# Four graph layers on eight cores: the last three items written out in an order of their own, with banks and operations moved for the last two

## The chip, the cores and the metric

The kernel runs on the eight cores of one Trainium2 chip. Each core works on an eighth of the graphs, with no exchange between cores. The time is that of the slowest core in device microseconds (us): the median of three runs before the change is 393.42 us (392.88 to 394.09).

## The reference

Input `x` is 128 graphs x 64 tokens x 384, `adj` is 128 x 64 x 64. Four layers follow each other, each with a residual and a layer norm around it:

```
x = layernorm(x + DiGCN(x, adj))        # two passes
x = layernorm(x + attention1(x, adj))   # 12 heads, projected
x = layernorm(x + attention2(x, adj))   # 12 heads, masked by adj
x = layernorm(x + relational(x, adj))   # two passes
```

The change lies in the last layer. For each of its two passes it computes, with h the pass's input:

```
u      = (h (h Wleft)^T on and above the diagonal, h (h Wright)^T below) / sqrt(384)
d      = exp(u) * adj
ctx    = (d / (rowsum(d) + 1e-10)) @ (h Wlin + b)
h      = relu((ctx - mean) / (std(ctx, ddof=1) + 1e-3) * a + b2)
```

Behind the second pass stands the outer norm: z = x + h, out = (z - mean(z)) / sqrt(var(z) + 1e-5).

## The kernel before, in words

A core has 16 graphs, handled as 8 pairs of 128 rows (PAIRS = 8). The work is cut into items: item n is pair n % 8 in pass n // 8. There are six passes in three stages of 16 items (RUN = 16): items 0 to 15 are DIGCN, 16 to 31 ATTN, 32 to 47 REL. LAST is item 47, so the last three items are 45, 46 and 47. Items 40 to 47 (pass 5) end with the residual and the outer norm.

There is no scheduler: each engine has its own program, written as steps, and `over_steps` calls the bodies of the three stages once for each step. `item(k)` is the item that entered its stage k steps ago. An engine does its instructions in the order in which they are written, and waits at semaphores. Where one waits, everything written behind it on that engine waits too. Matrix products run as three products of split operands (high and low parts, L483), to keep fp32 accuracy.

An item of stage REL passes through these pieces:

- TensorE: `transpose_x`; feature products for a pair of items (`feature_major`, 27 matmuls of 128x256 per matrix, into PSUM banks 3 to 5); `product` (u, L763); `value` (h Wlin, nine matmuls into bank 6); `transpose_delta` (L541, bank 2); `context` (L566, bank 1).
- ScalarE: `m_kept`, the copy of a feature product (L1013), `exponentials` (L868), the copy of the transposed d (L998), the copy of the value product (L1025), and `finish`, the last output (L851, scale and shift per row).
- VectorE (DVE): logits (L1375, L1381), mask and row sum (L1079, L1080), guard (L1095), statistics and mean of the context (L1112, L1118), `centre` (L1123), then `scale_and_offset` (L1132), `residual` (L1141), `z_statistics` and `z_aggregate` (L1146, L1152); these last four are called normalisation in what follows.
- GpSimd (POOL): masks of the item (L1634, L1637; u is multiplied by them), bias of the value product (L1622), `ctx_scale` (four operations on 128x1, L1518 to L1527: the row's factor from variance and row sum), `z_scale` (three operations, L1489 to L1495: factor and shift of the outer norm).
- SyncE: loads of adjacency rows, and the store of an output once it is ready.

In step s of the stage, the item entering is s, its pair's features are made at s+2 and s+3, the value product and masks at s+3, product, logits and context at s+4, `ctx_scale` at s+5, normalisation, `z_scale` and the output at s+6. For the last item the kernel before already has its own rules: its product, logits, exponential and value product come a step early.

## Time and profile before

| | |
|---|---|
| runs of the kernel | median 393.42 us (392.88 to 394.09) |
| the profiled execution | 394.87 us, its span on core 2 393.1 us |
| spans of the eight cores | 390.3 to 393.1 us |
| granted TensorE clock, mean of a core | 0.981 to 0.988 |
| busy: PE, PEld, DVE, ACT, POOL | 91%, 81%, 69%, 53%, 55% of the span |

The span runs from the first to the last instruction of the slowest core; the rest of the execution's time lies around it. PE stands for TensorE's matmuls, PEld for its weight loads, ACT for ScalarE. Times in the rows are microseconds from the span's start, unless marked ns. Busy shares are means over the whole; the change is at the end, where they differ.

### The profile page before, as it was taken

To read this page: it belongs to the slowest core of one execution; us is meant where nothing else is said; L and a number is where in the kernel's file an instruction comes from. 1 tells how busy PE (TensorE), PEld (TensorE's weight loads), DVE (VectorE), ACT (ScalarE), POOL (GpSimd) and SP (SyncE) were. 2 spreads that over 40 slices of the span, in tenths; PEclk is the share of its full clock that TensorE was granted. 3 is DMA by queue.
4 is the path that set the end of the run, shared out by engine and by line. 5 is a ranking of instruction groups with operands and counts; after the bars stand their busy time and mean duration, and the time that the engine had idled before them with its cause. 6 is when DMAs were issued, how large, how long until landed. Compare 5 with 4: busy or idle time off the path is not lost.

```text
span 393.1 us, 9369 instructions; the slowest of 8 cores (390.3 to 393.1 us)
## 1 busy us (share of the span) xinstructions
PE 358.6 (91%) x3206; PEld 318.9 (81%) x3206; DVE 270.6 (69%) x738; ACT 209.9 (53%) x464; POOL 215.2 (55%) x413
## 2 busy tenths in 40 slices
PE   8878899998999988999999999888999999999950
PEld 4767788896888878999999998877889898898930
DVE  3537789689998977977776777556356574647684
ACT  3734756575664654454547565554474645344322
POOL 7044645447566353444445566557556464657775
PEclk9989999999999999999999999999999999999995
DMA  7960403303202113112121211333022000001102
GB/s 186 231 183 40 110 5 80 112 3 109 64 8 63 27 26 86 27 44 86 27 86 26 86 27 28 97 92 96 3 74 67 17 8 13 8 14 49 36 21 80
DMA packets 21119, 24.04 MB, mean 61 GB/s; under 512 B 11344, under 2 KB 18000, under 8 KB 21072
## 3 DMA queue, kind: packets, MB, share of 16 engines
q1 hardware_dynamic: 21072, 23.44, 22.3%
q8 instruction: 26, 0.43, 0.5%
q14 instruction: 21, 0.17, 0.1%
HBM read 18.62 MB, written 1.57 MB: 51 GB/s over the span
## 4 chain that ended last, share of the span: by engine, by line
PE 68%; DVE 12%; issue 7%; POOL 6%; ACT 4%; DMA 1%; SPq 0%; DVEq 0%; POOLq 0%; ACTq 0%
PE bank L483 46%; PE bank L562 3%; PE bank L763 3%; PE bank L694 3%; PE bank L677 3%; PE bank L517 3%; PE bank L566 3%; DVE w_lo L1057 2%; PE bank L649 2%; POOL attn_work L1535 2%; DMA w_raw<-in_weights 1%; DVE denom L1091 1%; DVE stats L1112 1%; ACT hidden_or_k L963 1%; DVE zstats L1146 1%
## 5 line engine op out<-in xcount | busy, mean ns | idle before, releaser
L483 PE MATMUL bank<-w_hi,xt_hi 128*128 128x384 f32 x240 | 87.3, 364 | 1.0 <-DVE w_lo L1064 0.7
L483 PE MATMUL bank<-xt_hi,w_hi 128*128 128x256 f32 x288 | 82.8, 288 | 0.0
L483 PE MATMUL bank<-w_hi,xt_lo 128*128 128x384 f32 x240 | 81.0, 338 | 0.0
L483 PE MATMUL bank<-w_lo,xt_hi 128*128 128x384 f32 x240 | 80.9, 337 | 0.0
L483 PE MATMUL bank<-xt_lo,w_hi 128*128 128x256 f32 x288 | 79.8, 277 | 0.0
L483 PE MATMUL bank<-xt_hi,w_lo 128*128 128x256 f32 x288 | 79.7, 277 | 0.0
L1535 POOL TENSOR_TENSOR attn_work<-attn_work,vec 128x384 f32<-128x384 f32 x32 | 34.3, 1095 | 47.3 <-ACT attn_work L879 47.3
L1049 DVE TENSOR_TENSOR xt_lo<-bank,xt_hi 128x384 fp32r<-128x384 f32 x48 | 26.5, 552 | 47.3 <-ACT whole_inputs L816 37.4
L483 PEld LDWEIGHTS bank<-xt_hi,w_hi 128*128 128x128 f32 x288 | 54.1, 188 | 3.2 <-issue 3.1
L483 PEld LDWEIGHTS bank<-xt_lo,w_hi 128*128 128x128 f32 x288 | 54.1, 188 | 0.0
L483 PEld LDWEIGHTS bank<-xt_hi,w_lo 128*128 128x128 f32 x288 | 54.1, 188 | 0.0
L483 PEld LDWEIGHTS bank<-w_hi,xt_hi 128*128 128x128 f32 x240 | 45.5, 190 | 5.4 <-issue 3.0
L483 PEld LDWEIGHTS bank<-w_lo,xt_hi 128*128 128x128 f32 x240 | 45.7, 190 | 0.0
L483 PEld LDWEIGHTS bank<-w_hi,xt_lo 128*128 128x128 f32 x240 | 45.4, 189 | 0.0
L1588 POOL TENSOR_TENSOR attn_work<-attn_work,top 128x384 f32<-128x384 f32 x32 | 26.6, 831 | 24.6 <-DVE top L1295 22.8
L879 ACT ACTIVATE attn_work<-bank 64x384 f32<-64x384 f32 x64 | 31.0, 485 | 14.2 <-PE bank L483 9.3
L936 ACT ACTIVATE attn_work<-attn_work 128x384 f32<-128x384 f32 x32 | 16.7, 524 | 34.7 <-POOL attn_work L1588 34.7
L1622 POOL TENSOR_TENSOR graph_work<-graph_work,vec 128x384 f32<-128x384 f32 x16 | 16.0, 1002 | 31.0 <-ACT graph_work L1025 31.0
L811 ACT ACTIVATE xt_hi<-bank 128x384 fp32r<-128x384 f32 x48 | 23.4, 490 | 15.4 <-PE bank L517 14.9
L1489 POOL TENSOR_SCALAR zln<-zmv 128x1 f32<-128x1 f32 x32 | 8.1, 252 | 42.3 <-DVE zmv L1152 41.2
L851 ACT ACTIVATE normed<-z,zln 128x384 f32<-128x384 f32 x31 | 22.0, 710 | 16.9 <-POOL zln L1495 16.8
L1057 DVE TENSOR_TENSOR w_lo<-w_raw,w_hi 128x384 fp32r<-128x384 f32 x48 | 30.8, 682 | 0.0
(138 smaller groups left out, 771.0 us busy)
## 6 DMA issues: line engine op xcount, KB each, us to landing
w_raw<-in_weights SPq DMA_DIRECT2D x18, 576.0 KB, 4.2
v_in<-v_kept_tile SPq DMA_DIRECT2D x64, 49.5 KB, 2.0
vec<-in_vectors SPq DMA_DIRECT2D x6, 288.0 KB, 5.0
normed<-in_x SPq DMA_DIRECT2D x8, 192.0 KB, 9.9
edges<-in_adj SPq DMA_DIRECT2D x48, 32.0 KB, 1.8
out<-normed SPq DMA_DIRECT2D x8, 192.0 KB, 1.9
vec<-in_vectors SPq DMA_DIRECT2D x2, 480.0 KB, 6.1
vec<-in_vectors SPq DMA_DIRECT2D x4, 192.0 KB, 6.6
```

Of the source, the lines that this page charges most:

```text
L483: last = nc.tensor.matmul(outp, l(c), r(c), start=(c == 0 and k == 0), stop=(c == C - 1 and k == 2))
L517: last = nc.tensor.transpose(turned(n)[:, c * P:(c + 1) * P], source(n)[:, c * P:(c + 1) * P], ident[:, :])
L562: last = nc.tensor.matmul(bank[halves[g], ctx_bank(n), 0:D], delta2[:, b, halves[g]], values[:, b, g * D:(g + 1) * D], start=True, stop=True)
L811: nc.scalar.activation(xt_hi[:, n % 4].rearrange("p c i -> p (c i)"), turned(n), ACT.Copy).then_inc(xt_hi_ready.sem, 1)
L851: nc.scalar.activation(target(n), z_of(n), ACT.Identity, bias=zln[:, n % 2, 2:3], scale=zln[:, n % 2, 1:2]).then_inc(fin_ready.sem, 1)
L879: last = nc.scalar.activation(values[to, n % 2, g * D:(g + 1) * D], bank[halves[g], side_bank(n, m), 0:D], ACT.Copy)
L936: nc.scalar.activation(probs[:, 2 * first:2 * end], shifted[:, 2 * first:2 * end], ACT.Exp, scale=SCALE[n // PAIRS]).then_inc(probs_ready[ ...
L1049: nc.vector.tensor_tensor(xt_lo[:, n % 4].rearrange("p c i -> p (c i)"), turned(n), xt_hi[:, n % 4].rearrange("p c i -> p (c i)").bitcast( ...
L1057: nc.vector.tensor_tensor(w_lo[:, w, c], w_raw[:, m % RAW, c], w_hi[:, w, c].bitcast(fp32), ALU.subtract).then_inc(weights_lo, 1)
L1535: nc.gpsimd.tensor_tensor(both, both, vec[:, n // PAIRS % 2, g], ALU.add).then_inc(sides_kept[g].sem, 1)
L1588: nc.gpsimd.tensor_tensor(shifted[:, slots], scores[:, slots], top[:, n % 2, slots].unsqueeze(2).broadcast_to([P, count, N]), ALU.subtract ...
L1622: nc.gpsimd.tensor_tensor(lin_values[:, n % 2], lin_values[:, n % 2], vec[:, n // PAIRS % 2, 0], ALU.add).then_inc(lin_kept.sem, 1)
```

## The change

LAG of stage REL goes from 6 to 5: in all steps up to 16, normalisation and output of an item come one step earlier, and POOL makes `ctx_scale` in the step of the item's statistics, behind `z_scale` and the bias. `ctx_scale` has three operations instead of four (constants are folded into the guard and the sum). Steps 17 and 18 are written out on each engine, and there is no step 19 or later. In step 17, PE's second feature product is split, with a transposition between, and the value product of item 46 moves to step 18. In step 18 both products come first, then the value products of 46 and 47 (47 into bank 3), and item 47's context goes to bank 7. Item 47's value product is copied and biased by DVE; the last part of its row factor and its output (`finish_last`) are on DVE too.

```
-    LAG = {DIGCN: 4, ATTN: 7, REL: 6}
+    LAG = {DIGCN: 4, ATTN: 7, REL: 5}
...
+        LAST_CTX_BANK, LAST_LIN_BANK = 7, 3
...
```

On TensorE (`features` is the feature product, cut into chunks):

```
+                def end(s):
+
+                    if s == RUN + 1:
+                        product(LAST - 2)
+                        features(LAST - 1, 1, range(C - 1))
+                        transpose_delta(LAST - 2)
+                        features(LAST - 1, 1, (C - 1,))
+                        context(LAST - 2)
+                    elif s == RUN + 2:
+                        product(LAST - 1)
+                        product(LAST)
+                        value(LAST - 1, 0, lin_bank(LAST - 1))
+                        transpose_delta(LAST - 1)
+                        value(LAST, 0, lin_bank(LAST))
+                        context(LAST - 1)
+                        transpose_delta(LAST)
+                        context(LAST)
...
```

On ScalarE (`keep_features` and `keep_lin` copy the feature and the value product):

```
+                    if s == RUN + 1:
+                        exponentials(LAST - 2)
+                        take_delta_t(LAST - 2)
+                        keep_features(LAST - 1, 1)
+                        finish(LAST - 3)
+                    elif s == RUN + 2:
+                        exponentials(LAST - 1)
+                        exponentials(LAST)
+                        keep_lin(LAST - 1)
+                        take_delta_t(LAST - 1)
+                        take_delta_t(LAST)
+                        finish(LAST - 2)
+                        finish(LAST - 1)
...
```

On VectorE (`guard` adds 1e-10 to the row sum):

```
+            def scale_of_last():
+
+
+                b = LAST % 2
+                dve.wait_ge(*ln_root.upto(LAST))
+                dve.wait_ge(*denom_ready.upto(LAST))
+                nc.vector.tensor_scalar(ln[:, b, 2:3], ln[:, b, 1:2], (float(D) / (D - 1)) ** 0.5, denom[:, b],
+                                        ALU.mult, ALU.add).then_inc(ln_sum.sem, 1)
+                dve.wait_ge(*ln_sum.upto(LAST))
+                nc.vector.reciprocal(ln[:, b, 6:7], ln[:, b, 2:3]).then_inc(last_scale, 1)
...
+            def finish_last(n):
+                dve.wait_ge(*zln_scale.upto(n))
+                dve.wait_ge(*z_mean.upto(n))
+                nc.vector.tensor_scalar(target(n), z_of(n), zmv[:, n % 2, 0:1], zln[:, n % 2, 1:2],
+                                        ALU.subtract, ALU.mult).then_inc(last_ready, 1)
...
+                def keep_lin(n):
+
+                    dve.wait_ge(*value_ready[0].upto(n))
+                    dve.wait_ge(*ctx_ready.upto(n - 2))
+                    nc.vector.tensor_tensor(lin_values[:, n % 2], bank[:, lin_bank(n), 0:D], layer_vector(n, 0), ALU.add
+                                            ).then_inc(last_lin_kept, 1)
+
+                def normalise(n):
+                    scale_and_offset(n)
+                    residual(n)
+                    z_statistics(n)
+                    z_aggregate(n)
...
+                    if s == RUN + 1:
+                        take_logits(LAST - 2)
+                        mask(LAST - 2)
+                        guard(LAST - 2)
+                        normalise(LAST - 3)
+                        take_context(LAST - 2)
+                    elif s == RUN + 2:
+                        take_logits(LAST - 1)
+                        mask(LAST - 1)
+                        guard(LAST - 1)
+                        take_logits(LAST)
+                        mask(LAST)
+                        guard(LAST)
+                        normalise(LAST - 2)
+                        keep_lin(LAST)
+                        ctx_statistics(LAST - 1)
+                        ctx_aggregate(LAST - 1)
+                        ctx_statistics(LAST)
+                        ctx_aggregate(LAST)
+                        centre(LAST - 1)
+                        centre(LAST)
+                        scale_and_offset(LAST - 1)
+                        residual(LAST - 1)
+                        scale_and_offset(LAST)
+                        z_statistics(LAST - 1)
+                        residual(LAST)
+                        z_aggregate(LAST - 1)
+                        z_statistics(LAST)
+                        z_aggregate(LAST)
+                        finish_last(LAST)
...
```

On GpSimd:

```
-                    nc.gpsimd.tensor_scalar(at[0], var, float(D) / (D - 1), None, ALU.mult
-                                            ).then_inc(ln_step[0].sem, 1)
-                    pool.wait_ge(*ln_step[0].upto(n))
-                    nc.gpsimd.tensor_tensor(at[1], at[0], plus_half[:, :], ALU.pow).then_inc(ln_step[1].sem, 1)
...
+                    nc.gpsimd.tensor_tensor(at[1], var, plus_half[:, :], ALU.pow).then_inc(ln_root.sem, 1)
+                    if n == LAST:
+                        return
...
+                    if s == RUN + 1:
+                        make_masks(LAST - 1)
+                        z_scale(LAST - 3)
+                        ctx_scale(LAST - 2)
+                    elif s == RUN + 2:
+                        make_masks(LAST)
+                        z_scale(LAST - 2)
+                        add_bias(LAST - 1)
+                        ctx_scale(LAST - 1)
+                        ctx_scale(LAST)
+                        z_scale(LAST - 1)
+                        z_scale(LAST)
```

The first place is POOL's queue near the end of the program, before the change, from the bias of value 46 over the masks of 47, `ctx_scale` 45 and the bias of value 47 to `ctx_scale` 46 (rows of `graph_work<-graph_work,vec` are biases, of `edges` masks, of `ln` the context's scale):

```order
350 L1622 TENSOR_TENSOR graph_work<-graph_work,vec 128x384
351 L1634 TENSOR_TENSOR graph_work<-edges,triangle 128x64
352 L1637 TENSOR_TENSOR graph_work<-edges_t,triangle 128x64
353 L1518 TENSOR_SCALAR ln<-mv 128x1
354 L1521 TENSOR_TENSOR ln<-ln,plus_half 128x1
355 L1524 TENSOR_SCALAR ln<-denom,ln 128x1
356 L1527 TENSOR_TENSOR ln<-ln,minus_one 128x1
357 L1622 TENSOR_TENSOR graph_work<-graph_work,vec 128x384
358 L1518 TENSOR_SCALAR ln<-mv 128x1
359 L1521 TENSOR_TENSOR ln<-ln,plus_half 128x1
360 L1524 TENSOR_SCALAR ln<-denom,ln 128x1
361 L1527 TENSOR_TENSOR ln<-ln,minus_one 128x1
```

Here both biases stand ahead of every `z_scale` of items 44 to 47, and the masks of 47 ahead of `ctx_scale` 45. The same place with the change, from `ctx_scale` 45 over the masks of 47, `z_scale` 45 (rows of `zln`) and the bias of value 46 to `ctx_scale` 46:

```order
340 L1637 TENSOR_TENSOR ln<-mv,plus_half 128x1
341 L1642 TENSOR_SCALAR ln<-ln,denom 128x1
342 L1645 TENSOR_TENSOR ln<-ln,minus_one 128x1
343 L1749 TENSOR_TENSOR graph_work<-edges,triangle 128x64
344 L1752 TENSOR_TENSOR graph_work<-edges_t,triangle 128x64
345 L1608 TENSOR_SCALAR zln<-zmv 128x1
346 L1611 TENSOR_TENSOR zln<-zln,minus_half 128x1
347 L1614 TENSOR_SCALAR zln<-zmv,zln 128x1
348 L1740 TENSOR_TENSOR graph_work<-graph_work,vec 128x384
349 L1637 TENSOR_TENSOR ln<-mv,plus_half 128x1
350 L1642 TENSOR_SCALAR ln<-ln,denom 128x1
351 L1645 TENSOR_TENSOR ln<-ln,minus_one 128x1
```

The masks of 47 moved behind `ctx_scale` 45, the bias of value 46 behind `z_scale` 45, and the bias of value 47 left the engine.

The second place is DVE's queue, before the change, from the logits of 47 (first two rows) to `centre` 46; L1132 and L1141 are of item 44 here, the guard is that of 46:

```order
680 L1375 TENSOR_TENSOR graph_work<-bank,graph_work 128x128
681 L1381 TENSOR_TENSOR graph_work<-graph_work 128x64
682 L1132 SCALAR_TENSOR_TENSOR y_b<-y,ln,vec 128x384
683 L1079 TENSOR_TENSOR graph_work<-graph_work,edges 128x64
684 L1080 ISA graph_work,dsum<-graph_work,edges 128x64
685 L1080 ISA dsum 128x1
686 L1095 TENSOR_SCALAR denom<-dsum 128x1
687 L1141 SCALAR_TENSOR_TENSOR z<-y_b,normed 128x384
688 L1112 BN_STATS stats<-bank 128x6
689 L1118 BN_AGGR mv<-stats 128x2
690 L1123 SCALAR_TENSOR_TENSOR y<-bank,mv,vec 128x384
```

Normalisation of 44 lies around the mask of 47, and the context of 46 follows. The same with the change, from the logits of 47 to the statistics of 46; the four rows from L1206 to L1226 are normalisation 45:

```order
685 L1455 TENSOR_TENSOR graph_work<-bank,graph_work 128x128
686 L1461 TENSOR_TENSOR graph_work<-graph_work 128x64
687 L1138 TENSOR_TENSOR graph_work<-graph_work,edges 128x64
688 L1139 ISA graph_work,dsum<-graph_work,edges 128x64
689 L1139 ISA dsum 128x1
690 L1154 TENSOR_SCALAR denom<-dsum 128x1
691 L1206 SCALAR_TENSOR_TENSOR y_b<-y,ln,vec 128x384
692 L1215 SCALAR_TENSOR_TENSOR z<-y_b,normed 128x384
693 L1220 BN_STATS zstats<-z 128x6
694 L1226 BN_AGGR zmv<-zstats 128x2
695 L1473 TENSOR_TENSOR graph_work<-bank,vec 128x384
696 L1171 BN_STATS stats<-bank 128x6
```

Normalisation 45, whole, and the bias of value 47 now stand between the guard of 47 and the statistics of 46.

## Rows read from the trace of the kernel before

**Rows 1.** The page: busy us, share of the span, instructions; chain that ended last.
```profile
PE 358.6 (91%) x3206; PEld 318.9 (81%) x3206; DVE 270.6 (69%) x738; ACT 209.9 (53%) x464; POOL 215.2 (55%) x413
...
PE 68%; DVE 12%; issue 7%; POOL 6%; ACT 4%; DMA 1%; SPq 0%; DVEq 0%; POOLq 0%; ACTq 0%
```

**Rows 2.** Busy time of each engine by stretch, granted clock, DMA: step 16, the tail.
```profile
362.03:368.43 6.40, 6.40 (x52) 5.68 (x52) 4.02 (x14) 2.47 (x6) 4.88 (x11) 1.00 0.13 41
...
381.30:393.10 11.80, 0.00 (x0) 0.00 (x0) 6.36 (x16) 2.83 (x4) 7.35 (x17) 0.52 0.18 67
```

**Rows 3.** The chain in order of time: start us, us, what.
```profile
371.82 1.57 PE bank L483 x9
...
374.04 1.46 PE bank L763 x24
...
390.06 0.71 ACT normed L851
```

**Rows 4.** Timeline of ACT: start us, us, instruction [idle before, releaser].
```profile
371.80 0.81 ACT L1013 ACTIVATE m_kept<-bank 128x768 f32<-128x768 f32 x1 [1.95 <-PE bank L483]
...
377.87 0.49 ACT L1025 ACTIVATE graph_work<-bank 128x384 f32<-128x384 f32 x1
378.96 0.45 ACT L998 ACTIVATE graph_work<-bank 64x64 f32<-64x64 f32 x2 [0.60 <-PE bank L541]
```

**Rows 5.** Timeline of DVE: an earlier step's split, then items 45 and 46.
```profile
360.73 0.56 DVE L1049 TENSOR_TENSOR xt_lo<-bank,xt_hi 128x384 fp32r<-128x384 f32 x1 [1.65 <-ACT whole_inputs L816]
...
374.07 0.57 DVE L1112 BATCH_NORM_STATS2 stats<-bank 128x6 f32<-128x384 f32 x1 [1.85 <-PE bank L566]
374.67 0.18 DVE L1118 BATCH_NORM_AGGREGATE mv<-stats 128x2 f32<-128x6 f32 x1
374.89 0.62 DVE L1123 SCALAR_TENSOR_TENSOR y<-bank,mv,vec 128x384 f32<-128x384 f32 x1
375.42 0.28 DVE L1375 TENSOR_TENSOR graph_work<-bank,graph_work 128x128 f32<-128x128 f32 x1
...
376.57 0.08 DVE L1080 DVE_READ_ACCUMULATOR2_ANT dsum<- 128x1 f32 x1
```

**Rows 6.** Timeline of POOL: z-scale, masks, three operations of a context scale, bias.
```profile
372.31 0.23 POOL L1489 TENSOR_SCALAR zln<-zmv 128x1 f32<-128x1 f32 x1 [0.49 <-DVE zmv L1152]
...
373.29 0.26 POOL L1495 TENSOR_SCALAR zln<-zmv,zln 128x1 f32<-128x1 f32 x1
...
374.95 0.33 POOL L1634 TENSOR_TENSOR graph_work<-edges,triangle 128x64 f32<-128x64 f32 x1
...
375.97 0.57 POOL L1521 TENSOR_TENSOR ln<-ln,plus_half 128x1 f32<-128x1 f32 x1
...
376.99 0.55 POOL L1527 TENSOR_TENSOR ln<-ln,minus_one 128x1 f32<-128x1 f32 x1
378.44 0.99 POOL L1622 TENSOR_TENSOR graph_work<-graph_work,vec 128x384 f32<-128x384 f32 x1 [0.90 <-ACT graph_work L1025]
```

**Rows 7.** Timeline of PE: contexts 46 and 47, and the transposition between them.
```profile
377.90 0.91 PE L566 MATMUL bank<-graph_work 128*128 128x384 f32 x2 [0.54 <-ACT graph_work L998]
378.65 0.27 PE L541 MATMUL bank<-ident,graph_work 128*128 128x128 f32 x1
380.38 0.88 PE L566 MATMUL bank<-graph_work 128*128 128x384 f32 x2 [1.47 <-DVE y L1123]
```

**Rows 8.** Timeline of DVE: first and last operation of one item's normalisation (four operations).
```profile
384.08 0.60 DVE L1132 SCALAR_TENSOR_TENSOR y_b<-y,ln,vec 128x384 f32<-128x384 f32 x1
...
385.90 0.18 DVE L1152 BATCH_NORM_AGGREGATE zmv<-zstats 128x2 f32<-128x6 f32 x1
```

**Rows 9.** Groups of DVE instructions by line and form: busy us, mean ns.
```profile
L1095 DVE TENSOR_SCALAR denom<-dsum 128x1 f32<-128x1 f32 x16 | 2.3, 147 | 0.1
```

**Rows 10.** Core 0: its clock in one microsecond, and its timeline of PE there.
```profile
378.00:379.00 1.00, 1.00 (x2) 0.00 (x0) 0.55 (x2) 0.00 (x0) 0.83 (x3) 0.50 0.00 0
...
377.39 1.62 PE L566 MATMUL bank<-graph_work 128*128 128x384 f32 x2 [1.47 <-DVE y L1123]
```

More of the change, by code:

```diff
@@ L765, in product, with features @@
                     last.then_inc(u_ready.sem, 1)
-                def body(s, item):
-                    n = item(4)
-                    if n is not None and n != LAST:
-                        product(n)
-                    if item(3) == LAST:
-                        product(LAST)
-                    m, first = batch_at(s, item)
-                    if first is not None:
+                def features(first, m, chunks=range(C)):
+                    if 0 in chunks:
                         pe.wait_ge(*xt_lo_ready.upto(first + 1))
@@ L784, in body @@
                             pe.wait_ge(*qk_kept[1].upto(first - 1))
-                        feature_major(TWO_AT[m], first, m).then_inc(m_ready[m].sem, 2)
-                    if item(3) == LAST:
-                        value(LAST, 0, LIN_BANK)
+                    last = feature_major(TWO_AT[m], first, m, chunks)
+                    if C - 1 in chunks:
+                        last.then_inc(m_ready[m].sem, 2)
+                def end(s):
[14 more added lines that the diff above has]
+                        context(LAST)
+                def body(s, item):
+                    if s > RUN:
+                        return end(s)
+                    n = item(4)
+                    if n is not None:
+                        product(n)
+                    m, first = batch_at(s, item)
+                    if first is not None:
+                        features(first, m)
                     if n is not None:
@@ L791, in body @@
                         transpose_x(item(0))
-                    if item(3) is not None and item(3) != LAST:
+                    if item(3) is not None:
                         if item(3) % PAIRS == 0:
                             weights_split(item(3) // PAIRS, 2)
-                        value(item(3), 0, LIN_BANK)
+                        value(item(3), 0, lin_bank(item(3)))
                     if n is not None:
@@ L1002, in body @@
                 def body(s, item):
+                    if s > RUN:
+                        return end(s)
                     n = item(4)
[L1004 removed]
+                    if n is not None:
                         exponentials(n)
[L1006 to L1007 removed]
                     m, first = batch_at(s, item)
                     if first is not None:
[L1010 to L1015 removed]
@@ L1016, in body @@
-                    if n is not None and n != LAST:
+                        keep_features(first, m)
+                    if n is not None:
                         take_delta_t(n)
@@ L1389, in body @@
                 def body(s, item):
                     layer_begins(2, s - 3)
-                    n, ended = item(4), item(6)
+                    if s > RUN:
+                        return end(s)
+                    n, ended = item(4), item(5)
                     norm = ended is not None and ended // PAIRS in NORMED
-                    if n is not None and n != LAST:
+                    if n is not None:
                         take_logits(n)
                         mask(n)
-                    if item(3) == LAST:
-                        take_logits(LAST)
@@ L1414, in body @@
                         take_lo(item(0))
-                    if n is not None and n < LAST - 1:
+                    if n is not None:
                         take_context(n)
@@ L1647, in body @@
-                    if n is not None and n != LAST:
-                        add_bias(n)
                 return body
```

124 lines of the change are left out of this document (68 added, 56 removed).

## The prediction

> **What bounds the kernel now.** I read the page's shares first. PE is busy 91% of the span, far ahead of DVE, ACT and POOL, and the chain that ended last is PE for 68% of it [rows 1]. Then the stretches: the step from 362.03 to 368.43 us has PE busy for all of its 6.40 us, while POOL has work for 4.88 and DVE for 4.02; in the last 11.8 us PE has none [rows 2]. So until about 377 us the bound is PE; behind it comes a tail of DVE, POOL, ACT and one store. The chain in order of time gives the joint: the products of items 46 and 47 at 374.04, and at its end ScalarE's output of item 47 at 390.06 to 390.77 [rows 3]. From there to the end of the span (393.1) are 2.33 us for the store. What comes between is a row of small POOL operations and one statistics chain of DVE per item.
>
> The sum is made on core 2, the profiled one, against its span of 393.1. This execution took 394.87, so 1.8 us lie around the span, which the change doesn't touch; it was 1.45 above the median of the runs (393.42), and I carry the difference over to that median.
>
> **Steps 0 to 16: nothing.** Normalisation runs one step earlier (LAG 5), and POOL's scale of an item is made directly behind its statistics, so DVE's multiply by that scale now needs it within the same cycle. One POOL operation per item goes (0.2 us each), on an engine with room. Timed by rows: from the mean of an item (374.85 for item 45) DVE needs 1.80 us to get through centring, logits and mask to the multiply (376.65) [rows 5]; POOL's three operations take 1.57 [rows 6], and with the two hand-overs the scale is there 1.8 to 2.2 us after the mean. DVE is late by up to 0.4 us a step; what hides it is DVE's idle time of 1.65 us before `xt_lo` [rows 5]. If that cover were gone, the price would be PE's wait for `xt_lo` in steps 13 to 15, the only ones with both a residual norm and an input to split (rival D).
>
> **Step 17: PE gains 1.1 to 1.4 us.** The value product of item 46 (nine matmuls, 1.57 us [rows 3]) leaves this step. PE goes from the feature product straight to context 45, which ends at about 372.63, and the statistics of 45 start at 372.66 instead of 374.07: 1.41 earlier. Their mean (0.78 after the start [rows 5]) is at 373.44. The split feature product with the transposition between its chunks ends some 0.25 later, so ScalarE's copy starts at 372.05 instead of 371.80 and lasts 0.81 [rows 4]; product 46 starts at 372.9 instead of 374.04. Products 46 and 47 take 1.46 and end at 374.4, value 46 at 376.1, value 47 at 377.75. So PE is done with its dense work about as late as before, now with both value products behind the logits.
>
> **Step 18: the gain is lost in POOL's queue.** This is the main step. POOL works in program order, and there stand, as the listing of the change shows: z-scale 44, context scale 45, masks 47, z-scale 45, bias of value 46.
> - Z-scale 44 waits for DVE's normalisation of 44. The mask of 45 ends at 370.25 (that of 46, 376.65, less one step of 6.40 [rows 2, 5]), the multiply starts by 370.5, and normalisation takes 2.0 us (below), so 372.5. Z-scale: 1.24 us from its first start to its last end [rows 6], 372.6 to 373.85.
> - Context scale 45: 1.57 us, to 375.5. Masks 47, two operations of 0.33 [rows 6], only then: to 376.2. In the kernel before they stood ahead of this scale.
> - DVE's logits 47 wait for these masks, not for PE (product 47 is done at 374.4): start 376.25. From the start of the logits to the row sum of the masked exponentials it is 1.23 us, read on item 46: 375.42 to 376.65 [rows 5]. So 377.5, and 377.6 with the guard.
> - Only now does DVE run normalisation 45, which the written order puts behind the guard of 47: 2.0 us from multiply to last aggregate, as 384.08 to 386.08 [rows 8]. Done at 379.6.
> - Z-scale 45 on POOL: 379.7 to 380.95. Bias of value 46: 0.99 us [rows 6], to 381.9. Its input has been there since 377.9 (exponential 47, then ScalarE's copy, 0.49 [rows 4]); it waits 3.1 us behind a z-scale that has nothing to do with it.
> - Context 46 needs this bias: start 382.0, against 377.90 before [rows 7]. The transposition of 47 is queued behind it on PE: 0.75 after its start [rows 7], 382.75; ScalarE's copy of it is 0.31 behind and takes 0.45 [rows 4], 383.5; context 47 from 383.55 to 384.46 at 0.91 us. Its statistics and mean are done at 385.27; before, the mean of 47 came at 382.23. Three microseconds lost here.
>
> **The tail behind it: 1.3 us gained.** DVE has two centrings at 0.53 a piece (374.89 to 375.42 [rows 5]), then the operations of two items interleaved at 0.53 to 0.63 a piece: multiply 46 at 386.25, residual 46 at 386.9, the two tiny scale operations, multiply 47 at 387.8, statistics 46, residual 47, aggregate 46 at 389.5, statistics 47, aggregate 47 until 390.4. No row has the tiny reciprocal; bounded by nothing and by 0.6 (a large operation), I take 0.2 for each of the two, as the guard's 0.147 plus a wait [rows 9]. POOL's z-scales follow at 389.75: 1.25 for item 46, then two operations of item 47, 0.95, to 391.95. The last output is a DVE operation on 128x384 with one tensor input, which the trace lacks: at least the guard's 0.15 [rows 9], at most ScalarE's 0.71 [rows 3]; I take 0.55, a DVE pass of that shape. It ends at 392.5; with 2.33 for the store the span is 394.9. From the mean of 47 to the end that is 9.6 us instead of 10.9.
>
> By the Trainium skill ("VectorE: DVE Perf Modes", section "Mode 2×_2P"), a fp32 operation with one tensor input in SBUF can give two results a cycle; that would make the last output an estimated 0.2 us shorter and the sum 394.7. No run here shows it yet.
>
> **TensorE's clock: 1.6 us more.** In the sum above the last contexts are at the high clock. But PE would have nothing to do from 377.75 to 382.0. Core 0 shows what a lower clock costs: in the kernel before its granted clock stood at 0.50 (1.2 GHz) in the microsecond from 378, after PE had sat idle for 1.47 us, and its context 47 took 1.62 us instead of the 0.88 to 0.91 of core 2's contexts [rows 7]: 0.74 more [rows 10]. On core 2 the same gap of 1.47 us left the duration at the full clock's. The change's gap of 4.3 us is longer than either, so I take core 0's row: 0.74 for each of two contexts, and 0.13 for the transposition (no row; between nothing and a doubling, 0.27). Bounds 0 and 1.75, taken 1.6: span 396.5, 3.4 over before.
>
> The Trainium skill ("TensorE: Matmul & The Clock Gate", section "Part 1: The HAM clock gate (the "warmup" mystery)") says that the gate lets half of the clock through once the array has been idle. By this rule all eight cores pay as core 0 did, which is the sum with 1.6; by core 2's row none would.
>
> **Forecast:** 393.42 + 3.4 = 396.8 us, slower by 0.9%. Chance 0.53, own range 395.9 to 397.8.
>
> **Rivals.**
> - A. The same queue, but the clock holds through both contexts or falls only in the second. 394.9 to 395.7 for the span, so 395.2 to 396.0. For it: core 2's row at full clock. Against: the longer gap. 0.19.
> - B. Faster. The place is POOL's bias of value 46. If z-scale 45 were out of its way, context 46 would start 3.1 us earlier (bias 377.9 to 378.9, context at 379.0), and all behind it too: 394.9 - 3.1 = 391.8, 1.3 below before, 392.1 us. It decides at the point where normalisation 45 is done before 376.6, for which masks 47 would have to be ready at 373.2; by the written order they come behind context scale 45, whose mean alone is at 373.44. So it needs an error of mine in reading who waits for whom. 0.10.
> - C. No difference. The queue holds as told, at full clock, and the unknowns lie at their low ends: last output 0.15 (0.4 less), the two scale operations hidden (0.4 less). 394.1, so 394.4. For it: nothing in particular; against: all ends must be low. 0.14.
> - D. Slower still. DVE's lateness in steps 13 to 15 is more than the 1.65 us of cover and stops PE, at half a microsecond a step: 396.8 + 1.5 = 398.3. 0.04.
>
> **Numbers.** Runs of this kernel can tell about 0.3% (1.2 us) from no change. A and the forecast lie above that bound (394.6), B below the lower one (392.2), C inside. Slower 0.75, the same 0.16, faster 0.09. A range of 394.2 to 398.3 takes in the forecast, A, D's edge and C's upper half, and leaves B and the rest of C out.
>
> **What would show it.** Right: POOL's bias of value 46 some 3 us behind ScalarE's copy, with z-scale 45 directly before it; context 46 on PE after an idle time of about 4 us, released by POOL; DVE's logits 47 released by POOL's masks; contexts of 1.6 us with the granted clock at 0.50; steps of 6.4 us before 370 us, unchanged. Wrong: context 46 before 380 us, which would make it B; contexts at 0.9 us, A; PE waiting for `xt_lo` before 370 us, D. The forecast falls as a whole if the mean of 47 comes at or before 382.2 us.

## The result and the profile after

The changed kernel takes 396.77 us, median of four runs (396.01 to 397.45), against 393.75 (392.88 to 394.33) of the kernel before in the same comparison: ratio 1.0082, 95% interval 1.0061 to 1.0102. It is slower by 0.8%. The profiled execution took 396.46 us, its slowest core, core 4, has a span of 394.7, so 1.76 us lie around it; the eight spans run from 391.5 to 394.7. In some executions of the kernels below the four cores of a die ran at a lower granted clock and the time was 406 to 436 us; all medians and ratios here are of the other executions. In the rows after, the lines of kernel.py have moved: the context product is L584, the transposition L557, the normalisation L1206 to L1226, POOL's bias L1740, its masks L1749 and L1752, its z-scale L1608 to L1614 and its context scale L1637 to L1645.

The page of the changed kernel, its busy row (us, share of the span, instructions) and its chain that ended last:

```profile
PE 358.8 (91%) x3206; PEld 319.4 (81%) x3206; DVE 273.5 (69%) x742; ACT 208.8 (53%) x462; POOL 207.6 (53%) x394
...
PE 66%; DVE 14%; issue 8%; POOL 5%; ACT 4%; DMA 2%; SPq 0%; POOLq 0%; DVEq 0%; ACTq 0%
```

Against [rows 1] next to nothing has moved: PE has the same work, and DVE's share of the chain is 14% instead of 12%. Averages hide the change. The stretches of core 4 show it (columns: window and its length, busy us and instructions of PE, PEld, DVE, ACT, POOL, then the granted clock, DMA share and GB/s):

```profile
361.00:367.40 6.40, 6.40 (x53) 5.68 (x53) 4.11 (x14) 2.47 (x6) 4.24 (x10) 1.00 0.14 42
376.00:378.00 2.00, 0.19 (x2) 0.00 (x0) 1.90 (x5) 0.00 (x0) 0.09 (x1) 1.00 0.00 0
378.00:380.00 2.00, 0.00 (x0) 0.00 (x0) 0.27 (x1) 0.00 (x0) 1.81 (x4) 0.99 0.00 0
380.00:382.00 2.00, 1.76 (x3) 0.73 (x3) 0.10 (x1) 0.00 (x0) 0.10 (x1) 0.50 0.00 0
382.00:384.30 2.30, 1.73 (x3) 0.50 (x2) 0.65 (x2) 1.14 (x3) 1.29 (x3) 0.50 0.05 18
```

A step of 6.40 us is as full of PE as before [rows 2]. From 376.2 on something new stands: first DVE works alone, then POOL alone, and PE has nothing to do. After that the clock is at 0.50 (1.2 GHz). The timeline of PE gives the gap its releaser (columns: start us, us, instruction, idle before and what ended it):

```profile
370.10 0.81 PE L584 MATMUL bank<-graph_work 128*128 128x384 f32 x2
371.21 1.53 PE L781 MATMUL bank<-m_kept,whole_inputs 128*64 128x128 f32 x24 [0.30 <-ACT m_kept L1053]
...
380.24 1.62 PE L584 MATMUL bank<-graph_work 128*128 128x384 f32 x2 [4.05 <-POOL graph_work L1740]
381.66 0.42 PE L557 MATMUL bank<-ident,graph_work 128*128 128x128 f32 x1
382.62 1.65 PE L584 MATMUL bank<-graph_work 128*128 128x384 f32 x2 [0.54 <-ACT graph_work L1038]
```

These are contexts 45, 46 and 47, and they answer to [rows 7]: context 46 waited 4.05 us for POOL's bias, and each of the last two contexts takes 1.62 to 1.65 us instead of 0.88 to 0.91. POOL's own timeline says why the bias was late:

```profile
374.01 0.32 POOL L1752 TENSOR_TENSOR graph_work<-edges_t,triangle 128x64 f32<-128x64 f32 x1
377.91 0.23 POOL L1608 TENSOR_SCALAR zln<-zmv 128x1 f32<-128x1 f32 x1 [3.57 <-DVE zmv L1226]
378.22 0.56 POOL L1611 TENSOR_TENSOR zln<-zln,minus_half 128x1 f32<-128x1 f32 x1
378.89 0.26 POOL L1614 TENSOR_SCALAR zln<-zmv,zln 128x1 f32<-128x1 f32 x1
379.11 0.99 POOL L1740 TENSOR_TENSOR graph_work<-graph_work,vec 128x384 f32<-128x384 f32 x1
```

POOL stood still for 3.57 us at the z-scale of item 45. The bias behind it (0.99, as in [rows 6]) had its input long before; the timeline of ScalarE has the copy of value 46, done at 375.65:

```profile
375.18 0.47 ACT L1046 ACTIVATE graph_work<-bank 128x384 f32<-128x384 f32 x1
```

And DVE, which POOL waited for, was itself late behind POOL's masks of 47. Its timeline, from the logits of 47 to the end of normalisation 45, and the last output:

```profile
374.43 0.29 DVE L1455 TENSOR_TENSOR graph_work<-bank,graph_work 128x128 f32<-128x128 f32 x1 [0.72 <-POOL graph_work L1752]
...
375.79 0.62 DVE L1206 SCALAR_TENSOR_TENSOR y_b<-y,ln,vec 128x384 f32<-128x384 f32 x1
...
377.63 0.18 DVE L1226 BATCH_NORM_AGGREGATE zmv<-zstats 128x2 f32<-128x6 f32 x1
...
391.54 0.48 DVE L1231 TENSOR_SCALAR normed<-whole_inputs,zmv,zln 128x384 f32<-128x384 f32 x1 [1.60 <-POOL zln L1611]
```

A core reaches the last three items at a time that differs by about as much as the change is worth (the centring of item 44, DVE's `y<-bank,mv,vec`, starts between 365.48 and 368.48 us on the cores before, and between 364.5 and 366.9 after). So the readings below count from that start, which I call c44, on every core. Mean 47 is the end of the last aggregate of a context's statistics.

| us | context 46 starts | mean 47 done | mean 47 to end of last output | from there to the span's end | c44 to end |
|---|---|---|---|---|---|
| before | 9.4 | 13.75 (cores 0, 3: 14.3) | 8.5 (8.1) | 2.3 to 2.4 | 24.6 to 24.8 |
| after | 13.4 | 17.4 to 18.2 | 6.9 | 2.5 to 2.7 | 27.0 to 27.9 |
| bias 46 ahead of z-scale 45 | 10.0 | 14.0 (cores 4, 5: 14.5 to 14.6) | 6.9 | 2.6 to 2.7 | 23.5 to 23.6 (24.0 to 24.2) |
| masks 47 ahead of context scale 45 | 12.7 | 16.6 to 17.5 | 6.9 | 2.6 to 2.7 | 26.1 to 27.1 |
| both | 9.4 | 13.4 | 6.9 | 2.6 to 2.7 | 22.9 to 23.0 |
| PE kept busy | 13.4 | 16.6 | 6.9 | 2.6 odd cores, 3.4 even | 26.1, 27.0 |
| both, bias 46 on DVE | 9.15 | 13.0 | 6.9 | 2.3 to 2.4 | 22.2 to 22.3 |
| both, value 47 ahead of normalisation 45 | 9.4 | 13.2 | 7.6 | 2.6 to 2.7 | 23.3 to 23.5 |
| value 46 back in step 17 | 14.7 | 19.4 to 19.6 | 6.9 | 2.6 to 2.7, cores 0, 2, 4: 3.4 | 28.9 to 29.9 |
| tail's moves undone | 13.35 | 17.5 to 18.2 | 7.1 | 2.3 to 2.4 | 26.9 to 27.8 |

So the change wins 1.53 us in step 17 (the centrings of 44 and 45 are 4.88 apart instead of 6.41), loses all of it and more up to context 46, loses again in the contexts themselves, and wins back some 1.3 us from mean 47 to the end: +2.4 to +3.3 us from c44 on, against 3.0 in the runs. No run moves the two banks back. What the rows show of them is that context 47, which waited for DVE's centring of 46 before [rows 7], is released by ScalarE's copy of the transposed d after.

### The profile page after: what moved, and what is told of

The parts are those of the page before. It is cut to its first block, busy times and chain, and to the rows that moved or that the text cites. A ratio compares the mean times of both kernels' runs of the same rounds, so it can differ in the third digit from the quotient of the medians.

```text
span 394.7 us, 9351 instructions; the slowest of 8 cores (391.5 to 394.7 us)
## 1 busy us (share of the span) xinstructions
PE 358.8 (91%) x3206; PEld 319.4 (81%) x3206; DVE 273.5 (69%) x742; ACT 208.8 (53%) x462; POOL 207.6 (53%) x394
## 3 DMA queue, kind: packets, MB, share of 16 engines
q1 hardware_dynamic: 21072, 23.44, 22.3%
HBM read 18.62 MB, written 1.57 MB: 51 GB/s over the span
## 4 chain that ended last, share of the span: by engine, by line
PE 66%; DVE 14%; issue 8%; POOL 5%; ACT 4%; DMA 2%; SPq 0%; POOLq 0%; DVEq 0%; ACTq 0%
PE bank L497 44%; PE bank L580 3%; PE bank L695 3%; PE bank L584 3%; PE bank L531 3%; PE bank L712 3%; PE bank L781 3%; DVE w_lo L1116 2%; PE bank L667 2%; POOL attn_work L1653 2%; DMA w_raw<-in_weights 2%; DVE stats L1171 1%; DVE zstats L1220 1%; DVE denom L1150 1%; DVE y_b L1206 1%
## 5 line engine op out<-in xcount | busy, mean ns | idle before, releaser
L1706 POOL TENSOR_TENSOR attn_work<-attn_work,top 128x384 f32<-128x384 f32 x32 | 26.6, 832 | 24.6 <-DVE top L1375 22.8
L1608 POOL TENSOR_SCALAR zln<-zmv 128x1 f32<-128x1 f32 x32 | 8.1, 253 | 52.6 <-DVE zmv L1226 51.6
L1740 POOL TENSOR_TENSOR graph_work<-graph_work,vec 128x384 f32<-128x384 f32 x15 | 15.0, 1000 | 31.4 <-ACT graph_work L1046 31.4
L851 ACT ACTIVATE xt_hi<-bank 128x384 fp32r<-128x384 f32 x48 | 23.5, 491 | 14.4 <-PE bank L531 13.8
```

Source lines behind the costliest of these rows:

```text
L851: nc.scalar.activation(xt_hi[:, n % 4].rearrange("p c i -> p (c i)"), turned(n), ACT.Copy).then_inc(xt_hi_ready.sem, 1)
L1706: nc.gpsimd.tensor_tensor(shifted[:, slots], scores[:, slots], top[:, n % 2, slots].unsqueeze(2).broadcast_to([P, count, N]), ALU.subtract ...
L1740: nc.gpsimd.tensor_tensor(lin_values[:, n % 2], lin_values[:, n % 2], vec[:, n // PAIRS % 2, 0], ALU.add).then_inc(lin_kept.sem, 1)
```

## Experiments

All kernels are the changed one with an edit. The first four share runs of the kernel before (median 393.69), the last four too (393.66); ratios are to those, with a 95% interval.

### The bias of value 46 ahead of z-scale 45

On POOL, in step 18:

```
                         make_masks(LAST)
-                        z_scale(LAST - 2)
                         add_bias(LAST - 1)
+                        z_scale(LAST - 2)
```

> The changed kernel with two lines exchanged in POOL's order: the bias of value 46 ahead of z-scale 45. Queue theory (the bias stands behind a z-scale that it doesn't need, and contexts 46 and 47 hang on it): in core 4's times the bias runs from about 375.7 instead of 379.1, context 46 starts at 376.8 instead of 380.2, PE's gap before it falls from 4.05 us to under 1, both contexts take 0.9 instead of 1.62 and 1.65 us, the mean of 47 comes some 5 us earlier, and the kernel takes 396.8 - 5 = 391.8 us (391 to 393), less than the kernel before. Rival (DVE's chain of logits 47, normalisation 45 and the statistics behind them sets the end, and POOL waits along with it): 396 to 397, as the changed kernel. Rival (only the clock costs, the queue's wait is hidden): 395.

Measured: 392.45 us, ratio 0.9968 [0.9948, 0.9988]. Two lines of POOL in another order turn 0.8% slower into 0.3% faster; context 46 starts at c44 + 10.0 instead of 13.4, and both contexts are at the high clock on six cores. That settles where the loss was. The time lies in the range that I expected, but mean 47 comes 4.2 us earlier than on a core with both contexts at half clock, and not 5. The timeline of core 5 (rows of POOL, DVE and PE) shows the first reason, the normalisation's multiply beside the bias, and the second, the idle time of PE ahead of context 47:

```profile
376.34 1.00 POOL L1740 TENSOR_TENSOR graph_work<-graph_work,vec 128x384 f32<-128x384 f32 x1 [1.39 <-ACT graph_work L1046]
...
376.40 1.35 DVE L1206 SCALAR_TENSOR_TENSOR y_b<-y,ln,vec 128x384 f32<-128x384 f32 x1
...
377.49 0.88 PE L584 MATMUL bank<-graph_work 128*128 128x384 f32 x2 [0.68 <-POOL graph_work L1740]
...
379.76 1.45 PE L584 MATMUL bank<-graph_work 128*128 128x384 f32 x2 [1.28 <-DVE graph_work L1473]
```

The multiply takes 1.35 us instead of 0.62, and context 47 now waits for DVE's own bias of value 47 (L1473), which stands behind normalisation 45. I had priced neither. (On this core context 47 is at half clock too, after that wait of 1.28 us.)

### The masks of 47 ahead of context scale 45

On POOL, in step 17 instead of step 18:

```
                         z_scale(LAST - 3)
+                        make_masks(LAST)
                         ctx_scale(LAST - 2)
...
-                        make_masks(LAST)
```

> The changed kernel with the masks of 47 moved ahead of the context scale of 45 in POOL's order; the bias of value 46 stays behind z-scale 45. Queue theory: DVE's wait for the masks of 47 (0.72 us before its logits 47) goes, so normalisation 45, z-scale 45, bias 46 and everything behind come 0.7 us earlier; context 46 still starts after a gap of some 3.4 us: 396.8 - 0.7 = 396.1 us (395.6 to 396.5; a core whose clock then holds through context 46 gains another 0.7). Rival (DVE's chain alone sets the end): the same 0.7. Rival (masks are hidden): 396.8.

Measured: 396.21 us, ratio 1.0053 [1.0032, 1.0073]. Context 46 starts at 12.66, 0.70 earlier. So the masks are a link of the chain, as forecast, and a small one: with the z-scale still ahead of the bias the rest of the loss stays, and context 47 stays at half clock (1.62 to 1.65 us) on all cores.

### Both orders

The two edits above together.

> Both moves: masks of 47 ahead of the context scale of 45, and the bias of value 46 ahead of z-scale 45. Queue theory: the logits of 47 come 0.7 us earlier, with them exponential 47, ScalarE's copy of value 46 and the bias; context 46 some 4 us earlier than in the changed kernel, both contexts at the full clock, the mean of 47 some 5.6 us earlier: 391.1 us (390.3 to 392.3), 0.6 under the kernel with the bias alone moved, and faster than the kernel before by 0.5 to 0.8%. Rival (DVE's chain alone sets the end): 396.1.

Measured: 392.46 us, ratio 0.9960 [0.9941, 0.9978], 1.4 us over what I expected, and by the runs no better than the bias alone. Context 46 starts at 9.4, where it was before the change, both contexts take 0.88 on all cores, and the end is 4.0 to 4.9 us nearer to c44 than in the changed kernel. DVE's multiply is even longer here. The timelines of DVE and POOL on core 0:

```profile
375.95 1.46 DVE L1206 SCALAR_TENSOR_TENSOR y_b<-y,ln,vec 128x384 f32<-128x384 f32 x1
...
375.98 1.02 POOL L1740 TENSOR_TENSOR graph_work<-graph_work,vec 128x384 f32<-128x384 f32 x1 [0.77 <-ACT graph_work L1046]
```

In both kernels the multiply ends 0.41 us after POOL's add (375.95 + 1.46 against 375.98 + 1.02; 377.75 against 377.34 in the one above). That is what a multiply held up by the add would look like; the experiments on the biases of values 46 and 47 below test it.

### TensorE kept busy through its gap

Work is added whose output nobody reads:

```
                         value(LAST, 0, lin_bank(LAST))
+                        for k in range(21):
+                            nc.tensor.matmul(bank[:, 4, 0:D], w_hi[:, 4, k % C, 0:P], ..., start=True, stop=True)
                         context(LAST - 1)
```

> The changed kernel with 21 matmuls added (operands that are there, results into PSUM bank 4, read by nobody) between value product 47 and context 46, so that PE works through most of its 4 us of waiting; the queue stays as it is. Queue theory with the clock term: context 46 starts as late as before, but both contexts take about 0.9 us and the transposition 0.27 instead of 0.42, and the end comes 1.6 us earlier on a core that had both contexts at half clock: 396.8 - 1.5 = 395.3 us (394.7 to 396). Rival (the contexts' duration is hidden behind DVE): 396.8. Rival (the whole loss is the clock): 393.7 or less.

Measured: 395.64 us, ratio 1.0037 [1.0012, 1.0062]. PE's timeline on core 4, and then the stretches of that core around it:

```profile
380.26 0.88 PE L584 MATMUL bank<-graph_work 128*128 128x384 f32 x2 [0.35 <-POOL graph_work L1743]
380.98 0.27 PE L557 MATMUL bank<-ident,graph_work 128*128 128x128 f32 x1
381.79 0.91 PE L584 MATMUL bank<-graph_work 128*128 128x384 f32 x2 [0.54 <-ACT graph_work L1041]
```

```profile
376.00:380.00 4.00, 3.90 (x23) 3.58 (x21) 2.17 (x5) 0.00 (x0) 1.90 (x4) 1.00 0.00 0
380.00:382.00 2.00, 1.21 (x4) 0.65 (x5) 0.75 (x2) 0.68 (x3) 0.11 (x1) 1.00 0.00 0
```

Context 46 starts when it did, and all after it is at full clock: mean 47 comes 16.63 after c44 instead of 18.20. This is the clock's price alone, 1.57 us on a core that had both contexts at half clock. The queue's price, less what step 17 gained, is what is left of the loss: mean 47 at 16.63 against 13.75, 2.9 us. By the medians the runs gained 1.1 us and by the ratios 1.8, and neither can be told from 1.57 with intervals of about a microsecond to each side. On the even cores 0.7 us came back between the last output and the end (3.4 instead of 2.7); what goes with this stands at the tail, below.

### The bias of value 46 on DVE as well

The masks of 47 early, as above, and DVE copies and biases value 46 as it does value 47, ahead of normalisation 45; POOL's `add_bias` and ScalarE's `keep_lin` of 46 go:

```
                         guard(LAST)
+                        keep_lin(LAST - 1)
                         normalise(LAST - 2)
                         keep_lin(LAST)
```

> The kernel with both moves (masks of 47 early, bias of 46 ahead of z-scale 45), in which DVE also takes value 46 with its bias out of PSUM, as it does value 47; POOL's bias and ScalarE's copy of value 46 go. In the run with both moves DVE's multiply of 45 took 1.46 us instead of 0.62 while POOL added the bias beside it. Contention theory (POOL's add over two SBUF inputs holds up DVE's multiply over two SBUF inputs): without POOL's add the multiply is back at 0.62, DVE gains 0.84 and pays 0.45 for the new operation, context 47 starts some 0.45 us earlier: 392.1 us against 392.6 for both moves, within the noise of the time but to be read in the trace (from the centring of 44 to the end of the span 22.5 us instead of 22.9). Rival (the multiply is late for another reason, its scale for one): still 1.3 to 1.5 us, and no gain or a loss of 0.45.

Measured: 391.23 us, ratio 0.9938 [0.9916, 0.9960], the fastest kernel here: 0.6% less than before, and 1.4% less than the changed kernel (391.23 / 396.77). Its interval overlaps that of both orders, so the runs alone don't tell the two apart; from c44 to the end it is 22.2 to 22.3 us against 22.9 to 23.0. Expected were 392.1 us and 22.5; of what it came out below, 0.3 us is a shorter end behind the last output (2.3 to 2.4 us), which I had not forecast. DVE's timeline on core 7 has the multiply back at its length, though it starts, 8.68 us after c44, at a time at which POOL was adding in the kernel with both orders (8.24 to 9.26):

```profile
375.17 0.56 DVE L1472 TENSOR_TENSOR graph_work<-bank,vec 128x384 f32<-128x384 f32 x1
375.65 0.61 DVE L1205 SCALAR_TENSOR_TENSOR y_b<-y,ln,vec 128x384 f32<-128x384 f32 x1
```

DVE has 0.48 us of work more ahead of the multiply, and saves 0.85 in it.

### The bias of value 47 ahead of normalisation 45

The two orders, with POOL's bias where it was in them, and on DVE:

```
                         guard(LAST)
-                        normalise(LAST - 2)
                         keep_lin(LAST)
+                        normalise(LAST - 2)
```

> The kernel with both moves, in which DVE takes value 47 out of PSUM ahead of normalisation 45 instead of behind it; POOL's bias of 46 stays. Contention theory: the multiply of 45 now starts after POOL's add has ended and takes 0.62 us; DVE's wait for value 47 takes the place of the stall, context 47 no longer waits for DVE (1.28 us of PE's idle time before it fall to about 0.6), and DVE's own work then sets the mean of 47: 392.5 us, 0.1 better than both moves. Rival (the multiply is slow whatever runs beside it): 1.4 us again and the end 0.8 later, 393.4.

Measured: 392.24 us, ratio 0.9972 [0.9953, 0.9990]: not to be told from the two orders alone (0.9960), and from c44 to the end 0.4 to 0.5 us longer. The mechanism is confirmed and the gain is not. On core 4 DVE waits 1.05 us for value 47, so its multiply comes after POOL's add and takes 0.61 us. The timeline of that core, rows of POOL and DVE:

```profile
375.02 1.01 POOL L1740 TENSOR_TENSOR graph_work<-graph_work,vec 128x384 f32<-128x384 f32 x1 [0.77 <-ACT graph_work L1046]
...
376.14 0.56 DVE L1473 TENSOR_TENSOR graph_work<-bank,vec 128x384 f32<-128x384 f32 x1 [1.05 <-PE bank L497]
376.61 0.61 DVE L1206 SCALAR_TENSOR_TENSOR y_b<-y,ln,vec 128x384 f32<-128x384 f32 x1
...
381.57 0.62 DVE L1206 SCALAR_TENSOR_TENSOR y_b<-y,ln,vec 128x384 f32<-128x384 f32 x1 [0.59 <-POOL ln L1645]
```

Mean 47 comes 0.2 us earlier. But normalisation 45 is later, so POOL's z-scale 45 and the context scale of 46 behind it are too, and DVE's multiply 46 waits 0.59 us for that scale (last row). From mean 47 to the last output it is 7.6 us instead of 6.9.

### Value 46 back in step 17

```
                         features(LAST - 1, 1, (C - 1,))
+                        value(LAST - 1, 0, lin_bank(LAST - 1))
                         context(LAST - 2)
...
-                        value(LAST - 1, 0, lin_bank(LAST - 1))
```

> The changed kernel with the value product of 46 back in step 17, ahead of context 45, as in the kernel before; everything else as changed. Queue theory: context 45 and its mean come 1.57 us later, with them context scale 45, masks 47, logits 47, normalisation 45, z-scale 45 and the bias of 46: context 46 starts 1.3 us later than in the changed kernel though its value product is ready earlier, and the kernel takes 396.8 + 1.3 = 398.1 us (397.5 to 398.6). Rival (PE's order doesn't matter, since POOL is the bound from step 16 on): 396.8. Rival (an earlier value product lets the bias run earlier): 395 or less.

Measured: 398.67 us, ratio 1.0113 [1.0087, 1.0138], 1.9 us more than the changed kernel and at the upper end of what I expected. c44 to the centring of 45 is 6.44, the 1.53 us of step 17 are gone, and context 46 starts 1.34 later. So step 17's gain is real and does arrive at context 46; without it the change would lose 1.1% instead of 0.8%. Here too the end of three even cores is 0.7 us longer.

### The tail's moves undone

Row factor of 47 on POOL again, and the last output on ScalarE:

```
-                if n == LAST:
-                    scale_of_last()
-                else:
-                    dve.wait_ge(*ln_scale.upto(n))
+                dve.wait_ge(*ln_scale.upto(n))
...
-                        finish_last(LAST)
...
+                        finish(LAST)
```

> The changed kernel with the last item's row factor wholly on POOL again and its last output on ScalarE (with POOL's shift ahead of it), and nothing else undone. By the working of the prediction: DVE's two small operations (0.44 us from start to start in the changed kernel) leave the chain, POOL's shift (0.35 with its hand-over) comes into it, and ScalarE's 0.71 us take the place of DVE's 0.48: from the mean of 47 to the end of the span 9.7 to 9.8 us instead of 9.62, no difference in the time (396.8). Rival (the moves to DVE are what shortens the tail from 10.9 to 9.6): 10.9 again, 398.

Measured: 398.12 us, ratio 1.0112 [1.0080, 1.0145]. Its interval overlaps that of the changed kernel [1.0061, 1.0102], and the tail doesn't explain the 1.35 us between the medians: mean 47 to the last output is 7.08 instead of 6.93, the store is 0.3 shorter, and c44 to the end is 26.9 to 27.8, as in the changed kernel. So the moves to DVE are worth 0.15 us up to the last output and nothing at the end; the rival, that they are the tail's 1.3 us, falls. Over all cores and runs the mean span is 393.9 us here and 393.6 in the changed kernel, so on average a core has 0.3 of the 1.35 us, and the rest is how late the slowest core of a run happened to be.

What took the 1.3 us out of the tail is read from rows, and no run undoes it alone. Before, with mean 47 done at 382.23, POOL went from one scale to the next without a pause until the last output could start: z-scale 44, context scale 47, then z-scales 45, 46 and 47. The first rows of z-scale 44, context scale 47 and z-scale 45, and the last of z-scale 47:

```profile
381.97 0.23 POOL L1489 TENSOR_SCALAR zln<-zmv 128x1 f32<-128x1 f32 x1
...
383.45 0.22 POOL L1518 TENSOR_SCALAR ln<-mv 128x1 f32<-128x1 f32 x1
...
385.76 0.23 POOL L1489 TENSOR_SCALAR zln<-zmv 128x1 f32<-128x1 f32 x1
...
389.76 0.26 POOL L1495 TENSOR_SCALAR zln<-zmv,zln 128x1 f32<-128x1 f32 x1
```

After, z-scales 44 and 45 are done before mean 47, and behind it POOL stands idle for 3.54 us until DVE has the aggregate of 46:

```profile
389.32 0.23 POOL L1608 TENSOR_SCALAR zln<-zmv 128x1 f32<-128x1 f32 x1 [3.54 <-DVE zmv L1226]
```

## Why the prediction was right, and where it missed

The forecast was 396.8 us, and its main step, a bias late behind z-scale 45 with two contexts at half clock behind it, is what the rows of the slowest core show. That the time came out at 396.77 is luck in its last tenths: the loss was 3.0 us where the forecast had 3.4, and the kernel before took 393.75 in the comparison where the forecast started from 393.42. It also depends on which core is late: the two profiled cores reached c44 1.6 us apart. On the profiled core the forecast's points, counted from c44 (before, the centring of 45 at 374.89 less 6.41, so 368.48; after, 366.88):

| from c44, us | forecast | measured |
|---|---|---|
| mean 45 | 4.96 | 4.84 |
| logits 47 start | 7.77 | 7.55 |
| z-scale 45 starts | 11.2 | 11.03 |
| bias of value 46 starts | 12.5 | 12.23 |
| context 46 starts | 13.5 | 13.36 |
| context 47 starts, with the clock's term | 15.9 | 15.74 |
| mean 47, with the clock's term | 18.4 | 18.20 |
| last output ends | 25.6 | 25.14 |
| end | 28.0 | 27.86 |

**"Steps 0 to 16: nothing"** held. In a steady step the multiply of core 4 starts 0.05 us behind the row sum, so the scale isn't late at all (up to 0.4 us forecast), and DVE's idle time ahead of `xt_lo` is still there. DVE's timeline after, against [rows 5]:

```profile
359.14 0.56 DVE L1108 TENSOR_TENSOR xt_lo<-bank,xt_hi 128x384 fp32r<-128x384 f32 x1 [1.59 <-ACT whole_inputs L856]
...
362.19 0.08 DVE L1139 DVE_READ_ACCUMULATOR2_ANT dsum<- 128x1 f32 x1
362.24 0.62 DVE L1206 SCALAR_TENSOR_TENSOR y_b<-y,ln,vec 128x384 f32<-128x384 f32 x1
```

The means of c44 over the eight cores lie between 365.8 and 366.8 us in all ten kernels (366.7 before, 366.0 after), so no loss or gain ahead of it stands out of the spread of the cores. Rival D has nothing in its favour.

**"Step 17: PE gains 1.1 to 1.4 us"**: 1.53, slightly more, and the experiment with value 46 put back takes it away again.

**"Step 18: the gain is lost in POOL's queue"** held link by link: each wait of the chain has the releaser that the order of the instructions said, and no point of the table up to mean 47 is off by more than 0.3 us. The early bias and the early masks each undo the link that they should. Off the path, ScalarE's copy was done earlier than I had it (8.8 us after c44 instead of 9.4), so the bias waited 3.46 us behind it (379.11 less 375.65) and not 3.1.

**"The tail behind it: 1.3 us gained"** is right as a sum, by two misses that cancel. From mean 47 to the last output it was 6.93 us where the working has 7.23: the hand-over from DVE's aggregate of 46 to POOL's z-scale took 0.09 us (389.23 to 389.32) where I had 0.25, and the output 0.48 where I had 0.55; the two tiny operations, which no row had, start 0.24 apart and then 0.20, as taken. (The working has multiply 46 at 386.25, where its own two centrings of 0.53 give 386.33; measured, it starts 0.95 us behind mean 47.) The store behind the last output, carried over unchanged as 2.33, took 2.52 to 2.72. That second miss is a step that I didn't work out. The stores of items 46 and 47 are now 0.72 us apart in their release instead of 1.32, but that isn't it: two kernels here with the same spacing differ (2.6 to 2.7 with both orders, 2.3 to 2.4 with bias 46 on DVE). What goes with it is in the DMA records. On every core of the seven kernels with a long end, one packet of 8 KB of queue q14, which the page calls "instruction", starts 1.6 to 1.7 us after the last output, beside the last packets of the store. In the three kernels with a short end none does: it is there 8.6 us and more before that output in the kernel before, just before it with bias 46 on DVE, and 4 us after it with the tail's moves undone. On the cores with 3.4 us the store's own last packet starts only when that packet has ended (2.0 to 2.3 us after the output). No run moves this packet on purpose, so that it costs the 0.3 us, and on those cores 1.0, is not shown.

The estimate by the Trainium skill ("VectorE: DVE Perf Modes", section "Mode 2×_2P"), a last output shorter by 0.2 us, is not borne out: 0.48 us, less than 0.1 shorter than the 0.54 to 0.56 of operations of this shape with two inputs.

**"TensorE's clock: 1.6 us more"**: 1.57 on core 4 by the experiment that keeps PE busy. What missed is that I gave it to every core. Context 47 is at half clock on all eight (1.65 us), context 46 on four (cores 0, 1, 3, 4: 1.56 to 1.62), partly on two (cores 2 and 5: 1.15, 1.02), and on cores 6 and 7 it took 0.88 and 0.90 after the same idle time. Core 6, its timeline of PE, and then its stretches of one microsecond:

```profile
380.00 0.88 PE L584 MATMUL bank<-graph_work 128*128 128x384 f32 x2 [4.05 <-POOL graph_work L1740]
...
381.57 1.65 PE L584 MATMUL bank<-graph_work 128*128 128x384 f32 x2 [0.54 <-ACT graph_work L1038]
```

```profile
380.00:381.00 1.00, 1.00 (x3) 0.41 (x3) 0.08 (x1) 0.00 (x0) 0.00 (x0) 0.91 0.00 0
381.00:382.00 1.00, 0.46 (x2) 0.43 (x2) 0.67 (x2) 0.89 (x3) 0.15 (x1) 0.50 0.00 0
```

So rival A was true on two cores of eight; the slowest core of this execution pays in full, and the time is its. The Trainium skill ("TensorE: Matmul & The Clock Gate", section "Part 1: The HAM clock gate (the "warmup" mystery)") has half of the clock let through once the array has been idle; every core's context 47 agrees, and the context before it shows that the fall can come later than the work that follows the gap.

**Rival B** named the right lever, and nearly its price: 1.3 us below the kernel before with z-scale 45 out of the bias's way, where the run with that order has 1.2 (392.45 against 393.69). That is again two misses: context 46 starts 10.0 us after c44 and not 10.5, and mean 47 comes at 14.0 and not 13.7, since bias and normalisation then meet, as below, and context 47 waits for DVE.

## What to carry to other kernels

Read an in-order queue for what stands ahead of the operation that the critical engine waits for: a tiny operation of another item, whose input is late, held up a ready 1 us bias by 3.5 us, and swapping two lines was worth 1%. Price an idle time of TensorE twice, once as itself and once by the clock behind it (here 2.9, net of what step 17 gained, and 1.57 us), and by the core that pays the most. When an operation is moved earlier, look what it will then run beside: the gain forecast for the swap shrank by what the two engines took from each other.

## What the hardware showed that I had not expected

POOL's add of two SBUF operands (128x384, 0.99 to 1.02 us) holds up DVE's multiply with two SBUF operands (0.62 us alone): 1.35 us in the kernel with the early bias, 1.44 to 1.47 with both orders, ending 0.41 us after the add on all cores. It is 0.61 where the add is gone (bias 46 on DVE) and where the multiply comes after it (value 47 first). The add itself isn't slowed. The Trainium skill ("SBUF — State Buffer", section "Who interferes with whom") says that a DVE instruction with two SBUF inputs contends with a GpSimd instruction that reads SBUF, for a port pair that is an exclusive lock, and that the order of issue decides who blocks; that one of the two is held up by the other, the four kernels bear out. Whether it stands still for all of that time they don't tell: the 0.41 us that are left behind the add are less than the 0.62 that the multiply takes alone. The trace of before shows it the other way round, in the timeline of core 2:

```profile
380.88 0.60 DVE L1132 SCALAR_TENSOR_TENSOR y_b<-y,ln,vec 128x384 f32<-128x384 f32 x1
...
381.10 0.79 POOL L1527 TENSOR_TENSOR ln<-ln,minus_one 128x1 f32<-128x1 f32 x1
```

POOL's power on a 128x1 operand takes 0.79 us beside that multiply and ends 0.41 us behind it; it takes 0.55 where it runs alone [rows 6]. There the one that began later lost. With both orders the multiply's record begins 0.03 us ahead of the add's, and it lost all the same, so starts this close don't tell who has the ports.
